# All eight score tiles marked through the turned adjacency, with a magnitude pass each, in place of a mask product for every second tile

## The edit

All eight tiles of `turned` are filled with 2^100 times about 1. The mask product on TensorE goes, with the mask, the buffer `far` and their preparation on VectorE. ScalarE takes the magnitude of every tile, in the step in which it did so for even tiles, and every exponential is that of minus the magnitude.

```diff
-                nc.vector.scalar_tensor_tensor(out=turned[:, t], in0=junk[:], scalar=NEAR_ONE if t % 2 else LARGE, in1=turned[:, t],
+                nc.vector.scalar_tensor_tensor(out=turned[:, t], in0=junk[:], scalar=LARGE, in1=turned[:, t],
                                                op0=ALU.mult, op1=ALU.add).then_inc(s_gm, 1)
...
-        mask = mem.new("mask", [P, NT // 2, N], F8, 1)
-        far = mem.new("far", [P, P], BF16, 2)
...
                     last = nc.tensor.matmul(scores[:, g % 2, half(a)], y[part(a), j % 2, t * P:(t + 1) * P],
-                                            x_turned[part(a), n % 2], start=True, stop=(t % 2 == 0))
-                if t % 2 == 1:
-                    pe.wait_ge(s_far, 1)
-                    pe.wait_ge(s_mask, 1)
-                    for a in range(2):
-                        for k in range(2):
-                            last = nc.tensor.matmul(scores[part(k), g % 2, half(a)], far[:, part(k)],
-                                                    mask[:, t // 2, half(a)], start=False, stop=True)
+                                            x_turned[part(a), n % 2], start=True, stop=True)
                 last.then_inc(s_sc, 1)
...
             def exp_tile(g):
-                if g % 2 == 1:
-                    act.wait_ge(s_sub, g + 1)
-                    nc.scalar.activation(place(g), place(g), ACT.Exp).then_inc(s_exp, 1)
-                else:
-                    act.wait_ge(s_abs, g // 2 + 1)
-                    nc.scalar.activation(place(g), place(g), ACT.Exp, scale=-1.0).then_inc(s_exp, 1)
+                act.wait_ge(s_abs, g + 1)
+                nc.scalar.activation(place(g), place(g), ACT.Exp, scale=-1.0).then_inc(s_exp, 1)
...
-                if 0 <= g - LAG_ABS < TILES and (g - LAG_ABS) % 2 == 0:
+                if 0 <= g - LAG_ABS < TILES:
                     abs_tile(g - LAG_ABS)
...
                 else:
-                    for k in range(NT // 2):
-                        nc.vector.tensor_scalar(mask[:, k], graph[:, 2 * k + 1], 0.0, None, ALU.is_equal,
-                                                saturate=False).then_inc(s_mz, 1)
-                    dve.wait_ge(s_mz, NT // 2)
-                    nc.vector.memset(junk[:], 0.0).then_inc(s_mask, 1)
-                    dve.wait_ge(s_mask, 1)
+                    nc.vector.memset(junk[:], 0.0).then_inc(s_junk, 1)
+                    dve.wait_ge(s_junk, 1)
...
-            nc.vector.tensor_scalar(far[:], ident[:], FAR, None, ALU.mult).then_inc(s_far, 1)
```

More of the change, by code:

```diff
@@ L17 @@
 LOWEST = -3e38
-NEAR_ONE = 1 + 2.0 ** -20 + 2.0 ** -23
-LARGE = 2.0 ** 100 * NEAR_ONE
-FAR = -(2.0 ** 100)
+LARGE = 2.0 ** 100 * (1 + 2.0 ** -20 + 2.0 ** -23)
 TINY = 2.0 ** -46
@@ L581, in attention @@
         fin = mem.at(acted_at, "fin", [P, NT, C])
-        s_mask = sem("mask_ready")
-        s_far = sem("far_ready")
-        s_mz = sem("mask_parts")
+        s_junk = sem("junk_cleared")
         s_const = sem("consts_ready")
@@ L1165, in pipeline @@
                         nc.vector.scalar_tensor_tensor(out=turned[:, t], in0=turned[:, t],
-                                                       scalar=NEAR_ONE if t % 2 else LARGE, in1=turned[:, t],
+                                                       scalar=LARGE, in1=turned[:, t],
                                                        op0=ALU.not_equal, op1=ALU.mult).then_inc(s_gen, 1)
                     dve.wait_ge(s_gen, NT)
-                    nc.vector.memset(mask[:], 0.0).then_inc(s_mask, 1)
-                    dve.wait_ge(s_mask, 1)
-                else:
-                    for k in range(NT // 2):
-                        nc.vector.tensor_scalar(mask[:, k], graph[:, 2 * k + 1], 0.0, None, ALU.is_equal,
-                                                saturate=False).then_inc(s_mz, 1)
-                    dve.wait_ge(s_mz, NT // 2)
-                    nc.vector.memset(junk[:], 0.0).then_inc(s_mask, 1)
-                    dve.wait_ge(s_mask, 1)
+                else:
+                    nc.vector.memset(junk[:], 0.0).then_inc(s_junk, 1)
+                    dve.wait_ge(s_junk, 1)
                 def steps(k):
```

## The program it belongs to

```python
def gat_layer(x, graph, W, b):
    h = x @ W
    s = jnp.einsum('bnd,bmd->bnm', h, h) * graph
    s = jnp.where(s == 0.0, NEG_INF, s)
    a = jax.nn.softmax(s, axis=2)
    return jnp.einsum('bnm,bmd->bnd', a, h) + b
...
x = _layernorm(x + _L0_gnn_ref(x, adj, adj, L0_gnn_weight, L0_gnn_bias), axis=-1)
# eight heads of gat_layer, leaky relu, then one gat_layer more (_L1_gnn_ref)
x = _layernorm(x + _L1_gnn_ref(x, adj, ...), axis=-1)
```

## Where the time went without the edit

| | |
|---|---|
| time, median of 3 runs | 1785.02 us (1777.45 to 1785.55) |
| profiled execution: its own time, its span | 1784.97 us, 1783.2 us |
| mean granted TensorE clock | 0.974 |
| TensorE matmul busy | 1629.1 us (91%) |
| VectorE busy | 1581.0 us (89%) |
| GpSimd busy | 1504.4 us (84%) |
| ScalarE busy | 1100.7 us (62%) |

### One profiled run, no edit

One profiled execution on the slowest core, in us unless ns is written; L12 is line 12 of the kernel. 1 busy time (PEld: TensorE's weight loads), 2 busy tenths in 40 slices (PEclk: granted clock), 3 DMA queues, 4 the chain that ended last, 5 costly groups with the idle time before them and its releaser, 6 DMA issues.

```text
span 1783.2 us, 22557 instructions
## 1 busy us (share of the span) xinstructions
PE 1629.1 (91%) x7658; PEld 591.3 (33%) x7658; DVE 1581.0 (89%) x2134; ACT 1100.7 (62%) x1351; POOL 1504.4 (84%) x719
## 2 busy tenths in 40 slices
PE   3799599999999999999999999999999999998873
PEld 3587133333333333333333333333333332222210
DVE  2756799999999999999999999999999999888864
ACT  2101167767777777677677777777676766655654
POOL 1603199999999999999999999999999999887774
PEclk9999899999999999999999999999999999999986
DMA  6004101111111111111111111111111112222211
GB/s 169 1 8 119 40 31 43 37 44 48 49 37 37 56 42 43 43 43 37 49 48 44 37 37 49 49 42 43 43 37 37 55 36 72 68 79 70 61 49 48
DMA packets 87367, 88.13 MB, mean 49 GB/s; under 512 B 58610, under 2 KB 61234, under 8 KB 87252
## 3 DMA queue, kind: packets, MB, share of 16 engines
q1 hardware_dynamic: 83860, 84.39, 15.6%
q10 hardware_dynamic: 3072, 1.25, 0.4%
q0 software_dynamic: 320, 1.05, 0.2%
HBM read 79.44 MB, written 7.21 MB: 49 GB/s over the span
## 4 chain that ended last, share of the span: by engine, by line
PE 25%; DVE 20%; issue 15%; POOL 13%; DMA 11%; ACT 4%; SPq 1%; POOLq 0%; DVEq 0%
DVE junk L1190 13%; POOL ring L1073 10%; PE scores L825 10%; PE mixed L852 8%; DMA recip_scratch<-recip 4%; DMA recip_b<-recip_scratch 4%; DVE ring L1194 3%; POOL mixed_n L1081 3%; PE scores L832 3%; DMA max_b<-max_scratch 3%; ACT ring L967 2%; PE small L810 2%; PE extra L887 2%; DVE acted L1116 1%; ACT acted L1015 1%
## 5 line engine op out<-in xcount | busy, mean ns | idle before, releaser
L1073 POOL TENSOR_TENSOR ring<-ring,max_b 128x1024 f32<-128x1024 f32 x576 | 1349.1, 2379 | 55.9 <-DVE ring L1194 35.6
L1190 DVE CUSTOM_DVE_ANT_0 junk<-scores,graph 128x1024 bf16<-128x1024 f32 x576 | 700.7, 1216 | 56.2 <-PE scores L825 50.8
L1194 DVE SCALAR_TENSOR_TENSOR ring<-scores,graph_turned 128x1024 f32<-128x1024 f32 x576 | 702.7, 1220 | 0.0
L825 PE MATMUL scores<-x_turned,y 64*128 64x512 f32 x2304 | 627.1, 630 | 29.4 <-DVE ring L1194 28.0
L852 PE MATMUL mixed<-ring,x_rows 128*64 128x512 f32 x2304 | 553.6, 600 | 14.9 <-ACT ring L967 14.8
L962 ACT ACTIVATE ring<-ring 128x1024 f32<-128x1024 f32 x288 | 304.2, 1056 | 211.1 <-POOL ring L1073 209.1
L825 PEld LDWEIGHTS scores<-x_turned,y 64*128 64x128 f32 x2304 | 184.1, 186 | 423.8 <-issue 216.8
L970 ACT ACTIVATE ring<-ring 128x1024 f32<-128x1024 f32 x288 | 300.8, 1044 | 0.0
L967 ACT ACTIVATE ring<-ring 128x1024 f32<-128x1024 f32 x288 | 300.0, 1042 | 0.0
L852 PEld LDWEIGHTS mixed<-ring,x_rows 128*64 128x64 f32 x2304 | 161.4, 139 | 246.7 <-issue 154.6
L832 PE MATMUL scores<-mask,far 128*64 128x512 fp8e4 x1152 | 181.1, 394 | 0.0
(11 more groups left out here) (129 smaller groups left out, 902.1 us busy)
## 6 DMA issues: line engine op xcount, KB each, us to landing
max_b<-max_scratch SPq DMA_DIRECT2D x72, 512.0 KB, 3.6
recip_b<-recip_scratch SPq DMA_DIRECT2D x144, 128.0 KB, 2.8
graph<-in_adj SPq DMA_DIRECT2D x16, 512.0 KB, 4.5
y<-h_scratch SPq DMA_DIRECT2D x32, 128.0 KB, 4.4
x_scratch<-rows SPq DMA_DIRECT2D x8, 256.0 KB, 2.8
x_rows<-x_scratch SPq DMA_DIRECT2D x16, 128.0 KB, 2.4
sum_scratch<-mixed_s SPq DMA_DIRECT2D x128, 2.0 KB
h_scratch<-h_acc SPq DMA_DIRECT2D x8, 256.0 KB, 3.0
```

What stands on the lines that cost most here:

```text
L825: last = nc.tensor.matmul(scores[:, g % 2, half(a)], y[part(a), j % 2, t * P:(t + 1) * P], x_turned[part(a), n % 2], start=True, stop=(t % ...
L1073: nc.gpsimd.tensor_tensor(place(g), place(g), max_b[:, j % 2], ALU.subtract).then_inc(s_sub, 1)
L1190: nc.vector.tensor_tensor_reduce(out=junk[:], in0=scores[:, g % 2], in1=graph[:, t], scale=1.0, scalar=LOWEST, op0=ALU.mult, op1=ALU.max, ...
L1194: nc.vector.scalar_tensor_tensor(out=place(g), in0=scores[:, g % 2], scalar=TINY, in1=turned[:, t], op0=ALU.add, op1=ALU.mult).then_inc(s_ ...
```

## Forecast, written ahead of the run

TensorE and GpSimd were taken to pace the kernel together, with GpSimd's 20.0 us per job staying. Head jobs gave about nothing, output jobs about 10 us and the start a few: 1785 - 13 is 1772 us, between 1745 and 1808.

## On the chip

New time over old: 0.9963, so close to no change.

| | before | after |
|---|---|---|
| median of 20 runs each, timed together | 1781.5 us (1770.1 to 1787.5) | 1774.9 us (1767.6 to 1779.0) |
| ratio after to before | | 0.9963, 95% interval 0.9948 to 0.9979 |
| profiled execution, span | 1783.2 us | 1776.7 us |

A forecast was written before the change was run, and what follows sets the result against it.

The forecast's parts named there:

- TensorE and GpSimd pace together: Head jobs: GpSimd's 20.0 us per job stay, so at most 0.4 us per job, some 26 us over 64, returns.
- The 2.5 us per job taken for TensorE's relief: Head jobs: removing the mask product takes 121.4 us over 49 jobs, 2.5 us per job, off TensorE.
- copies the maxima 0.5 us later: Head jobs: an added magnitude pass delays ScalarE's copy about 0.5 us, GpSimd waits, the job stays about 20.4 us.
- About 10 us of gain in the output jobs: Eight output jobs at the end: TensorE busier than GpSimd, so about 10 of the 20 us taken from TensorE show.
- A few us at the start: Kernel start: a few us gained because VectorE no longer builds the mask.
- The sum, 1772 us, and the range: Whole kernel: 1785 - 13 is 1772 us, between 1745 and 1808; chance of faster 0.46, of slower 0.29.
- within 0.5%: Whole kernel: the case that the time changes by no more than 0.5%, chance 0.25.
- The way to slower: ScalarE, at 93% and in order, also waits for TensorE's products; lateness reaches GpSimd as 1 us per job, about 1810 us.

## Review

### Why the prediction was right in its total and wrong in two of its terms and in the reason of a third

The main cause of the measured outcome, 6.6 us out of 181 us of removed matmuls, is that GpSimd paced the kernel beside TensorE and its work was left as it was. Its shifts and normalising passes kept it busy for 980 us in 49 head jobs, 20.0 us each; the job took 20.45 us before and 20.31 after. It was shown from both sides. With the mask product removed and no magnitude added (the relief alone; zeros of odd tiles then keep a weight) the kernel took 1768.3 us, 15.3 under the 1783.7 of the kernel before beside it. With the magnitudes on all tiles and the mask product kept (the magnitudes alone) it took 1.0051 of the time before, and the changed kernel 0.9963, so under ScalarE's full load the relief is worth about the same, 0.88% or 15.7 us. With the shift cut to half its columns, the same removal together with the magnitudes was worth 36 us, 1736.9 to 1701.0 us.

- **TensorE and GpSimd pace together, so at most 0.4 us per head job, 26 us, can come back.** Right as a bound. The relief alone brought 0.19 us per head job, and 0.21 with all magnitudes in both kernels. The 2.5 us per job taken for TensorE's relief was the busy time of the removed matmuls' line; the engine's own fell from 20.2 to 18.8 us per job (197.5 and 184.7 of 200 us), by 1.4. The gain came through the chain of the reciprocals: GpSimd waited 17.9 us per 1,000 us for them before, 17.6 with the magnitudes alone, 5.4 with the relief alone and 6.2 after the change. That wait goes with the mask product and not with the magnitudes.
- **ScalarE, with a magnitude more in the steps before it, copies the maxima 0.5 us later, and GpSimd waits for that in every job.** This step failed. GpSimd's wait for the maxima went from 7.0 to 10.2 us in 1,000 us, 0.07 us per job, and it was 9.7 us with the mask product gone and no magnitude added. The copy ended 4.80 us (median of 46 head jobs) ahead of the end of the shifts of the job before it, and 4.78 us ahead after the change, so it came no later. The magnitudes alone lengthened the head job by 0.07 us. ScalarE was counted as if it had no room: it still sat idle 71 us per 1,000 us for GpSimd after the change. That it catches up while GpSimd takes its normalising pass of 1.29 us in each job is a reading of the timeline that no run tried. So the head jobs gave 8.0 us net where the prediction had about nothing.
- **About 10 us of gain in the output jobs, since TensorE was busier there than GpSimd (189 against 180 of 200 us).** This step failed, in sign. GpSimd normalises each job's product in one pass; from the pass of the 57th head job to that of the last output job the kernel took 3.7 us more. The parts read −3.5 us for the relief alone and +6.7 us for the magnitudes alone, and with half the shift the same change cost 8.4 us there. The window that was read, 1400 to 1600 us, held head jobs alone for its first half: the first score tile of an output job was written into the ring at 1506.9 us. In the window behind it TensorE idled 14.5 of 100 us, and VectorE was the busiest (length, busy PE, PEld, DVE, ACT, POOL, clock, DMA, in the kernel before):

```profile
1600.00:1700.00 100.00, 85.49 (x420) 24.26 (x418) 89.32 (x129) 60.20 (x126) 74.03 (x34) 0.93 0.24 67
```

  So no engine was busy all of the time there. Halving the shift shortened the part from the 57th pass to the last by 32 us in the kernel before: GpSimd and the chains through it, with ScalarE in them, decide. Here the lateness that had been forecast for the head jobs did appear: in the first three output jobs the copy of the maxima ended 4.1 to 4.2 us ahead of the shifts of the job before it with the magnitudes on all tiles (the changed kernel, and the magnitudes alone), and 4.8 us ahead in the kernel before and with the relief alone. At the end ScalarE finished its last exponential 5.2 us after GpSimd's last shift, where it was 2.0 us before, and this is about 3 us of the 6.7; where the rest arises was not tried. These stage times are from one profiled execution each.
- **A few us at the start, where VectorE no longer builds the mask.** Right in size, 2.2 us at the first normalising pass, and wrong in the reason. These are VectorE's first passes over scores, before and after, with the idle time in front of them:

```profile
195.52 1.22 DVE L1190 CUSTOM_DVE_ANT_0 junk<-scores,graph 128x1024 bf16<-128x1024 f32 x1 [6.06 <-PE scores L825]
```

```profile
194.84 1.23 DVE L1167 CUSTOM_DVE_ANT_0 junk<-scores,graph 128x1024 bf16<-128x1024 f32 x1 [8.74 <-PE scores L819]
```

  VectorE waited for TensorE in both kernels, so building the mask (2.5 us) held nothing up; the lead of 0.7 us stood already at 153 us, ahead of the mask. GpSimd's first shift came 0.4 us later after the change. The gain came in the first jobs behind it, and with TensorE's relief: GpSimd waited 1.96 us for the second job's maxima and 1.60 us for the first reciprocals before, 1.12 and nothing after, and the first normalising pass stood at 264.3 us with the magnitudes alone and at 262.8 us with the relief alone.
- **The sum, 1772 us, and the range.** That the total of 1774.9 us came out near is luck: two wrong terms offset each other, head jobs −8.0 for about 0 and output jobs +3.7 for −10. A change of 0.37% lies within 0.5%, which had been given a chance of 0.25, less than faster and slower. The way to slower, a lateness of 1 us per job, was not met.

### What to carry to other kernels

When two engines are within a few per cent of the same period, price the relief of one by the other's busy time per job; here 2.5 us per job of matmuls taken from TensorE gave 0.19. Before a cost on a third engine is charged in full, look at its idle time just in front of the step in question, and at what the paced engine does between. A stage that ends a kernel needs its own evidence on what paces it, from a window that holds that stage alone: the engine that was busiest in the window read was the wrong one, and cutting the work of another in half told so at once. Work added to an engine with room to spare can still show where the last job drains, as about 3 us did here.

### What the runs showed of the hardware that had not been expected

The mask product also kept TensorE's clock up. While the pipeline fills, the score matmuls alone come in bursts of about 1.1 us every 2.3 us. The window of 206 to 216 us, first before and then after (length, busy times, granted clock, DMA):

```profile
206.00:216.00 10.00, 6.44 (x30) 1.71 (x26) 10.00 (x13) 0.27 (x1) 0.00 (x0) 1.00 0.01 3
```

```profile
206.00:216.00 10.00, 8.78 (x20) 2.58 (x22) 9.73 (x14) 0.27 (x1) 0.00 (x0) 0.54 0.00 0
```

With the mask product the clock stayed at 1.00; without it, it fell to 0.54, that is, for most of the stretch to the lower of its two levels, 1.2 GHz. One tile's scores then took 2.08 us:

```profile
204.09 1.13 PE L819 MATMUL scores<-x_turned,y 64*128 64x512 f32 x4 [1.15 <-DVE ring L1171]
...
208.64 2.08 PE L819 MATMUL scores<-x_turned,y 64*128 64x512 f32 x4 [0.57 <-DVE ring L1171]
```

All three kernels without the mask product show the fall (0.54 in the changed kernel, 0.56 with the relief alone and 0.83 with half the shift), all three with it stay at 1.00. In the changed kernel it cost about a microsecond: VectorE's work on the first tiles began 0.7 us earlier than before, and GpSimd's first shift 0.4 us later (218.9 and 218.5 us). With half the shift, where the fall was shorter, no such loss is seen (22.9 us from one to the other with the mask product and without). The Trainium skill, page "TensorE: Matmul & The Clock Gate", part 1, says that a gate sets the clock by how busy the array has been recently; the traces agree, with the numbers above.

A shift pass of 1024 columns took 2.38 us on GpSimd and one of 512 columns 1.28 us. The Trainium skill, page "GPSIMD Engine Reference", section 3.1, has 4,497 ns for a tensor_tensor addition on 2,048 fp32 elements, of which the half is 2.25 us as an estimate; the traces have 6% more.
